# A fused sequence, attention and feed-forward kernel: z1's evacuation ahead of xn, larger tables, and denominators with heads on partitions

## The edit

Five things are changed. ScalarE evacuates z1 before it computes xn, takes the key exponentials in the middle of z3's evacuations and the query exponentials after z1, and runs an exponential of one column ahead of z3's rounding. VectorE takes the statistics of tile s+2 first in its step, and the second scan and the inversion between or around the two biases; GpSimd adds b2 later. The denominators are summed with the heads on partitions (16 x 128 instead of 128 x 16), inverted there, and spread over the channels by a product with the transposed head pattern; ScalarE's copy `den_out` and four transposes go. TensorE spreads them right after the second product. In the prologue the tables of pairs 16 to 63 are built in one call (before: 16 to 31, 32 to 47 and the rest), w2 is loaded in two halves by SyncE, and the weights' sums, transposes and roundings are reordered.

```diff
@@ sync, prologue
+            def load_w2(d0, d1):
+                sp.dma_start(w2_raw.rearrange("p (d f) -> p d f", d=DC)[:, d0:d1],
+                             w2.rearrange("(d p) f -> p d f", p=P)[:, d0:d1]).then_inc(w2_in, 16)
+            load_w2(0, 2)
...
             load_h(0, 0)
+            load_w2(2, 4)
@@ gpsimd, step
-                if has(s, 0):
-                    pool.wait_ge(xc_ready, s + 1)
...
-                    nc.gpsimd.tensor_tensor(h1[:, half, :], h1[:, half, :], b2_bc, ADD).then_inc(h1b_ready, 1)
                 if more:
...
                     powers(s + POOL_LEAD, 1 - half, 0)
                 if has(s, 1):
                     numerator(s + 1)
...
                     rstd(s, ve3, ve3_ready, rstd3, rstd3_ready)
+                if more:
+                    coefs(s + POOL_LEAD, 1 - half, 0)
                 if has(s, 1):
                     deviation2(s + 1)
+                if has(s, 0):
+                    pool.wait_ge(xc_ready, s + 1)
...
+                    nc.gpsimd.tensor_tensor(h1[:, half, :], h1[:, half, :], b2_bc, ADD).then_inc(h1b_ready, 1)
                 if more:
-                    coefs(s + POOL_LEAD, 1 - half, 0)
                     coefs(s + POOL_LEAD, 1 - half, 1)
@@ scalar, step (exps order: 0 is the keys, 1 the queries)
                     z3_out(s - 1, 0)
                 if has(s, 1):
-                    exps(s + 1, (1,))
+                    exps(s + 1, (0,))
                 if has(s, -1):
                     z3_out(s - 1, 1)
+                if has(s, 0):
+                    z1_out(s)
+                if has(s, 1):
+                    exps(s + 1, (1,))
                 if has(s, 2):
                     norm1_apply(s + 2, half)
-                if has(s, 0):
-                    z1_out(s)
...
                     gelu(s, 1)
-                if has(s, 1):
-                    den_out(s + 1)
-                if has(s, 0):
                     square3_of(s)
+                    nc.scalar.activation(exp_unused, eps, ACT.Exp)
                     z3_in(s)
-                if has(s, 2):
-                    exps(s + 2, (0,))
                 if has(s, 1):
                     norm2_apply(s + 1, 1 - half)
@@ vector
-                V.tensor_scalar(den_inv, ps_k[:, 0:HEADS], DEN_EPS, None, MAX).then_inc(den_clipped, 1)
+                V.tensor_scalar(den_inv, ps_k[0:HEADS, 0:P], DEN_EPS, None, MAX).then_inc(den_clipped, 1)
...
             def step(s, half, rows):
+                if has(s, 2):
+                    norm1(s + 2, half)
                 if has(s, 1):
                     key_map(s + 1)
                     running_sum(s + 1, 1)
+                    query_map(s + 1)
+                    query_sum(s + 1)
                     key_value(s + 1)
-                if has(s, 2):
-                    norm1(s + 2, half)
+                if has(s, 0):
+                    bias1(s, 0)
                 if has(s, 1):
                     running_sum(s + 1, 0)
-                    query_map(s + 1)
-                    query_sum(s + 1)
+                    invert(s + 1)
                 if has(s, 0):
-                    bias1(s, 0)
                     bias1(s, 1)
-                if has(s, 1):
-                    invert(s + 1)
                 if has(s, -1):
                     residual2(s - 1, 1 - half)
+                if has(s, 1):
+                    divide(s + 1)
                 if has(s, 0):
                     mean3(s)
                     norm3(s)
-                if has(s, 1):
-                    divide(s + 1)
...
-            tables(2 * TP, 4 * TP, second_tables)
+            ternary(0, 1)
+            tables(2 * TP, 8 * TP, second_tables)
...
-            tables(6 * TP, PAIRS, tables_ready, late_squares, 6 * TP, late_work)
+            tables(8 * TP, PAIRS, tables_ready, late_squares, 8 * TP, late_work)
@@ tensor
-                    ins = nc.tensor.matmul(ps_k[:, 0:HEADS], qs[:, k * P:(k + 1) * P], head_sum[:, k, :],
+                    ins = nc.tensor.matmul(ps_k[0:HEADS, 0:P], head_sum[:, k, :], qs[:, k * P:(k + 1) * P],
...
-                    ins = T(ps_q[:, k * P:(k + 1) * P], den_all[:, k * P:(k + 1) * P])
+                    ins = nc.tensor.matmul(ps_q[:, k * P:(k + 1) * P], head_spread[:, k * P:(k + 1) * P], den_inv,
+                                           start=True, stop=True)
...
                     second_product(s, (3,))
+                if has(s, 1):
+                    spread(s + 1)
                 if has(s, 2):
                     project(s + 2, "v", range(1, DC))
                 if has(s, 1):
-                    spread(s + 1)
-                if has(s, 2):
-                    project(s + 2, "k", range(0, 2))
-                if has(s, 1):
                     output_product(s + 1)
                 if has(s, 2):
-                    project(s + 2, "k", range(2, DC))
+                    project(s + 2, "k")
                     project(s + 2, "q", range(0, 2))
```

More of the change, by code:

```diff
@@ L109, in early_fusion_kernel @@
         FREE = 2 * FF + FF // 2
-        den_all = arena[:, 0, FREE:FREE + D]
+        head_spread = arena[0:HEADS, 0, FREE:FREE + D]
         xqT = arena[:, 0, FREE + D:FREE + D + D // 2].bitcast(bf16).rearrange("p (f n) -> p f n", f=DC)
@@ L122, in early_fusion_kernel @@
         b2_bc = arena[:, 1, 3 * FF + 3 * D:3 * FF + 4 * D]
-        LATE = (PAIRS - 6 * TP)
+        LATE = (PAIRS - 8 * TP)
         late_squares = arena[:, 0, 0:18 * LATE].rearrange("p (r l n) -> p r l n", r=2, l=9)
@@ L155, in early_fusion_kernel @@
         eps = col(21)
+        exp_unused = col(72)
         shift1, shift2 = col(22), col(27)
@@ L166, in early_fusion_kernel @@
         square3 = col(68)
-        den_inv = col(96, HEADS)
+        den_inv = arena[0:HEADS, 0, FREE + 11 * D // 2 + 64:FREE + 11 * D // 2 + 64 + P]
         ps_t = ctx.enter_context(nc.psum_tensor("bank0", [P, 512], f32))
@@ L207, in early_fusion_kernel @@
         den_done = sem("den_done"); den_clipped = sem("den_clipped"); dinv_ready = sem("dinv_ready")
-        spread_done = sem("spread_done"); den_all_ready = sem("den_all_ready")
+        spread_done = sem("spread_done"); heads_T = sem("heads_T"); head_spread_ready = sem("head_spread_ready")
         outT_ready = sem("outT_ready"); wout_done = sem("wout_done"); h1_ready = sem("h1_ready")
@@ L446, in step @@
                     coefs(4, 0, 1)
-                if has(s, 0):
-                    pool.wait_ge(xc_ready, s + 1)
-                    if is_static(s):
-                        pool.wait_ge(b2_in, 16)
-                    nc.gpsimd.tensor_tensor(h1[:, half, :], h1[:, half, :], b2_bc, ADD).then_inc(h1b_ready, 1)
                 if more:
-                    if is_static(s) and s == 1:
-                        pool.wait_ge(tables_ready, 2)
+                    if is_static(s) and s == 2:
+                        pool.wait_ge(tables_ready, 1)
                     powers(s + POOL_LEAD, 1 - half, 0)
@@ L462, in step @@
                     rstd(s, ve3, ve3_ready, rstd3, rstd3_ready)
+                if more:
+                    coefs(s + POOL_LEAD, 1 - half, 0)
                 if has(s, 1):
                     deviation2(s + 1)
+                if has(s, 0):
+                    pool.wait_ge(xc_ready, s + 1)
+                    if is_static(s):
+                        pool.wait_ge(b2_in, 16)
+                    nc.gpsimd.tensor_tensor(h1[:, half, :], h1[:, half, :], b2_bc, ADD).then_inc(h1b_ready, 1)
                 if more:
-                    coefs(s + POOL_LEAD, 1 - half, 0)
                     coefs(s + POOL_LEAD, 1 - half, 1)
@@ L489, in _ @@
             coefs(3, 1, 1)
-            pool.wait_ge(tables_ready, 1)
             powers(4, 0, 0)
@@ L507, in w_sum @@
                 raw, sem_in, unused = ((w1_raw, w1_in, abs_out1), (w2_raw, w2_in, abs_out2))[i]
-                if j == 0:
-                    act.wait_ge(sem_in, 16)
+                if j == 0 or (i == 1 and j == 2):
+                    act.wait_ge(sem_in, 16 + 8 * j * i)
                 if i or j:
@@ L595, in z3_in @@
                                          ).then_inc(z3_ready, 1)
[L597 to L602, removed]
             def square3_of(t):
@@ L653, in _ @@
                 w_sum(0, j)
-            act.wait_ge(wqkv_in, 16)
-            act.dma_start(w2_raw.rearrange("p (d f) -> p d f", d=DC),
-                          w2.rearrange("(d p) f -> p d f", p=P)).then_inc(w2_in, 16)
             for j in range(3):
@@ L660, in _ @@
             w_rescale(0, 3)
[L661 to L664, removed]
             w_sum(1, 0)
             w_sum(1, 1)
+            norm1_apply(0, 0)
+            xT_out(0)
+            w_evacuate(0, 0)
+            w_evacuate(0, 1)
+            w_sum(1, 2)
+            w_sum(1, 3)
             exps(0, (0,))
@@ L669, in _ @@
             w_evacuate(0, 3)
-            w_sum(1, 2)
             exps(0, (1,))
-            w_sum(1, 3)
             rows_out(1)
@@ L676, in _ @@
```

(42 more changed lines are left out.)

## The program it belongs to

```python
V = exp(dA_log[:, :, None] * arange(512))
rows = 2 * einsum('chn,hnl->chl', Ct, V).real          # 8 x 256 x 512
h = concatenate([rows, txt], axis=1)                   # 8 x 333 x 512
# attention on layernorm(h), 16 heads of 32
q, k, v = split(layernorm(h) @ w_qkv, 3); q, k = elu(q) + 1, elu(k) + 1
kv_t = decay * kv_(t-1) + k_t * v_t;  ks_t = decay * ks_(t-1) + k_t
den = clip(sum over the head (q * ks), 1e-6, None)
h = h + (q * kv / den) @ w_out
# feed-forward: 512 -> 2048 -> 512
z = gelu(quant(layernorm(h)) @ ternary(w1).T + b1)
y = layernorm(z) * gamma + beta
out = h + quant(y) @ ternary(w2).T + b2
# quant(x): scale = 127 / max|x| of the row, round(x * scale) / scale
```

## Baseline

| | |
|---|---|
| median of 3 runs | 846.58 us |
| the profiled execution: its own time | 848.34 us |
| its span | 846.6 us |
| busy: TensorE / its weight loads | 617.5 us (73%) / 457.0 us (54%) |
| busy: VectorE | 538.6 us (64%) |
| busy: ScalarE | 408.0 us (48%) |
| busy: GpSimd | 353.9 us (42%) |
| granted TensorE clock, mean | 0.867 of full speed |

### Profiler output for the unedited kernel

The page is one execution under the profiler, slowest core; times in us unless marked ns, Lnnn a source line. Parts: engine busy times, 40 slices in busy tenths (PEclk is TensorE's granted clock), DMA queues, the critical chain, the costliest instruction groups (busy, mean ns, idle before and its releaser), DMA issues.

```text
span 846.6 us, 12929 instructions
## 1 busy us (share of the span) xinstructions
PE 617.5 (73%) x4760; PEld 457.0 (54%) x4800; DVE 538.6 (64%) x811; ACT 408.0 (48%) x521; POOL 353.9 (42%) x381
## 2 busy tenths in 40 slices
PE   2238573968879779797797797976976969769653
PEld 1237372746657457475584565754745746548321
DVE  6977786557556666476566764755657647556843
ACT  1735562444456444554464445544644455345442
POOL 0256494675483764945747546022022020220110
PEclk8559695989889899898998998988989889889896
DMA  7920050001110101001000011010000000000000
GB/s 248 411 86 26 2 188 12 14 12 26 26 26 26 22 15 29 21 25 25 25 25 14 23 26 27 26 26 14 26 2 24 13 12 25 12 12 14 13 3 19
DMA packets 29538, 34.28 MB, mean 40 GB/s; under 512 B 18004, under 2 KB 19412, under 8 KB 28604
## 3 DMA queue, kind: packets, MB, share of 16 engines
q1 hardware_dynamic: 28396, 26.17, 10.7%
q10 hardware_dynamic: 1104, 7.60, 2.4%
HBM read 24.07 MB, written 10.96 MB: 41 GB/s over the span
## 4 chain that ended last, share of the span: by engine, by line
DVE 28%; PE 18%; issue 15%; ACT 11%; POOL 10%; POOLq 0%; ACTq 0%; DVEq 0%
PE bank_pair L1171 11%; DVE arena L944 6%; DVE small L948 5%; DVE arena L937 5%; ACT arena L594 3%; DVE arena L926 3%; POOL small L424 3%; POOL small L413 2%; PE bank L1143 2%; PE bank_qk L1181 2%; POOL small L419 2%; ACT arena L587 1%; ACT arena L569 1%; ACT L555 1%; PE bank L1041 1%
## 5 line engine op out<-in xcount | busy, mean ns | idle before, releaser
L1171 PE MATMUL bank_pair<-w1T,arena 128*128 128x512 bf16 x317 | 108.8, 493 | 121.5 <-ACT arena L587 118.7
L1143 PE MATMUL bank_qk<-xT,wqkv_sb 128*128 128x128 f32 x1344 | 164.5, 279 | 0.8 <-ACT xT L546 0.8
L1143 PEld LDWEIGHTS bank_qk<-xT,wqkv_sb 128*128 128x128 f32 x1344 | 159.5, 195 | 10.3 <-issue 10.2
L926 DVE SCALAR_TENSOR_TENSOR arena<-bank_pair,small,arena 128x1024 f32<-128x1024 f32 x42 | 53.9, 1284 | 168.6 <-PE bank_pair L1171 168.6
L1171 PEld LDWEIGHTS bank_pair<-w1T,arena 128*128 128x128 bf16 x336 | 37.7, 118 | 178.7 <-issue 108.9
L413 POOL TENSOR_TENSOR small<-small 128x1 f32<-128x1 f32 x42 | 25.2, 600 | 229.6 <-DVE small L906 148.1
L594 ACT ACTIVATE arena<-arena,small 128x1024 f32<-128x1024 f32 x42 | 49.9, 1234 | 126.5 <-DVE small L955 126.5
L424 POOL TENSOR_TENSOR small<-small 128x1 f32<-128x1 f32 x63 | 34.6, 549 | 176.7 <-DVE small L939 173.4
L1157 PE MATMUL bank<-w2T,arena 128*128 128x512 bf16 x315 | 80.9, 390 | 18.5 <-ACT arena L580 17.9
L1198 PE MATMUL bank<-wout_sb,arena 128*128 128x512 f32 x168 | 82.9, 639 | 13.8 <-DVE arena L896 13.0
L1143 PE MATMUL bank<-xT,wqkv_sb 128*128 128x128 f32 x672 | 84.3, 280 | 0.0
(11 more groups left out here) (159 smaller groups left out, 1173.2 us busy)
## 6 DMA issues: line engine op xcount, KB each, us to landing
h_sb<-token_rows SPq DMA_DIRECT2D x21, 256.0 KB
out_dram<-arena SPq DMA_DIRECT2D x20, 256.0 KB
arena<-in_L_ffn_w_dram SPq DMA_DIRECT2D x1, 4096.0 KB, 17.9
arena<-in_L_ffn_w_dram ACTq DMA_DIRECT2D x1, 4096.0 KB, 16.7
token_rows<-kst SPq DMA_DIRECT2D x16, 256.0 KB, 2.6
wqkv_sb<-in_L_attn_w_qkv_dram SPq DMA_DIRECT2D x1, 3072.0 KB, 25.0
token_rows<-in_txt_dram SPq DMA_DIRECT2D x1, 1232.0 KB
w1T<-in_x_dram SPq DMA_DIRECT2D x1, 1024.0 KB, 5.5
```

Source lines behind the costliest of these rows:

```text
L926: V.scalar_tensor_tensor(g_ff[:, part], pair[:, :], r1, b1_bc[:, part], MULT, ADD).then_inc(gpre_ready, 1)
L1143: ins = nc.tensor.matmul(bank[:, f * P:(f + 1) * P], wqkv_sb[:, k, w0 + f * P:w0 + (f + 1) * P], xT[:, k, :], start=(k == 0), stop=(k == D ...
L1171: ins = nc.tensor.matmul(ps_f[j % 2][:, :], xqT[:, k, :], w1T[:, k, 512 * j:512 * j + 512], start=(k == 0), stop=(k == DC - 1))
```

## Forecast, written ahead of the run

One serial chain per step of 34.2 us, not an engine, was taken as the bound. Saving 6 us in each of 21 steps, 126 us, and a few more from the prologue gave 716 us, range 688 to 762.

## On the chip

Faster: a run takes 15.9% less time than it did.

The changed kernel takes 712.01 us (median of 4 runs, 711.71 to 713.47) beside 847.33 us for the kernel before in the same runs: a ratio of 0.8408, with a 95% interval from 0.839 to 0.8426. The forecast was 716 us, 688 to 762.

The account below looks back on a forecast made before the run.

Parts of the forecast that it names:

- its sum: Loop step counted from z3's scale: z1's evacuation ends at 10.2 us and the first product starts there, 5.9 us earlier.
- The transposes: TensorE's transposes of z1: only near 9.4 us after the scale, as before, because other TensorE work comes first.
- Table load and key exponentials: ScalarE ahead of xc: the exponential's table loaded early, 1.28 us off the path, and key exponentials taken from in front.
- the tail: From the second bias's end, near 18 us, to the next scale: 9.4 us as before, plus a little for the division.
- steps without rows: Loop steps without GpSimd's row work: about 27 us, beside about 28 with rows.
- the serial chain: Each loop step of 34.2 us is bound by one serial chain, not by an engine.
- a few: Prologue: a few us saved, beside the loop's 126 us.
- The losses that were feared: Loop: VectorE's 23 us per step grow tighter, and GpSimd's deviation comes later.
- opposite case: GpSimd delays each deviation by as much as reordering saves, larger tables lengthen the prologue: 855 us; chance of slower 0.03.

## Review

### Why the prediction was right

**The main cause.** The change removes one wait that two in-order queues passed on. Before, the first product of the feed-forward part of tile s waited for ScalarE's evacuation of z1; that stood in ScalarE's queue behind xn of tile s+2; xn waited for statistics that VectorE took only after a key map, a scan and a product. The rows of before, from the statistics (L851) by way of GpSimd's deviation (L419) to xn (L562), directly ahead of the evacuation at 453.14:

```profile
448.68 0.68 DVE L851 BATCH_NORM_STATS2 small<-h_sb 128x6 f32<-128x512 f32 x1
...
451.64 0.76 POOL L419 TENSOR_SCALAR small<-small 128x1 f32<-128x1 f32 x1 [0.17 <-POOL small L424]
...
452.43 0.81 ACT L562 ACTIVATE xn<-h_sb,small 128x512 f32<-128x512 f32 x1 [5.84 <-POOL small L419]
```

TensorE idled 118.7 us for that evacuation in 19 steps; after the change 0.8 us is left of it. With both moves undone (evacuation behind xn, statistics late) and all else as changed, the kernel took 800.2 us instead of 712.0, and the wait was back with 84.5 us. That is 88.2 of the 135.3 us.

**Neither move does it alone.** With only the evacuation put back the kernel took 744.5 us, with only the statistics put back 741.6 us: 32.5 and 29.6 us, together 62.1, less than 88.2. With the evacuation's move alone made in the kernel before, 817.0 us: 30.2 us of gain. There TensorE started the first half of the product 6.1 us sooner and then, in the step that was read, idled 3.46 us for xn, whose transposes stand ahead of the second half in its own queue (78.5 us in 20 steps). The prediction named both moves and was right to count them together, but its sum had only ScalarE's queue in it: that late statistics would also hold TensorE, ahead of the second half, it did not say. An expectation made later, that the evacuation's move alone would bring most of the gain, failed by a factor of about three.

**Where z1 and the product come.** Times here count from z3's scale, the reciprocal on VectorE with which a step was taken to begin. The forecast had the evacuation end at 10.2 us and the second bias at 18 us; in a step with rows (407.80 to 436.50) they end at 9.2 and 17.6. The transposes, which the forecast left near 9.4 us, were done at 8.5. The evacuation started right behind them, 0.04 us later, where it had waited 6.0 us before. The Trainium skill (PSUM — Partial Sum Buffer, section Engine vs sequencer instructions) says of ScalarE, VectorE and GpSimd that their queues are strictly first in, first out. The trace agrees: in the kernel before, the input of the evacuation was there at about 447.1, and it started at 453.14, after xn at 452.43.

**Table load and key exponentials.** The forecast took 1.28 us of table load and the key exponentials from the path. With these put back the kernel took 730.7 us: 18.7 us, 0.8 us in a step with rows and 1.5 in one without, less than the 2.5 us of the three instructions. Part of them had been hidden, since xc waits for GpSimd's shift until 3.25 us after the scale anyway; xc came 1.65 us later without rows. In a step with rows the row product fills part of the rest: TensorE then waited 0.32 us ahead of the second product, without rows 1.33.

**The steps that missed, and nearly cancelled.** First, the tail. The forecast gave it "today's 9.4 us and a little". That is from the end of the second bias to the next scale. Without GpSimd's row work it is 9.4 us (557.65 to 567.09), but with it 11.1 us (425.38 to 436.50), because GpSimd's row work now runs while VectorE normalises z3: the powers beside the first of two long operations (L932), the coefficients beside the second (L939). The timeline of after, twice with row work and once without:

```profile
402.04 1.07 POOL L408 TENSOR_TENSOR kprod<-coef,tab 128x512 f32 x1
402.11 3.15 DVE L939 SCALAR_TENSOR_TENSOR arena<-arena,small 128x2048 f32<-128x2048 f32 x1 [0.66 <-POOL small L431]
403.07 3.12 POOL L409 TENSOR_TENSOR kprod<-coef,tab 128x512 f32 x1
...
426.66 1.27 POOL L397 TENSOR_TENSOR low<-kprod 128x512 f32<-128x512 f32 x1
...
426.85 3.22 DVE L932 SCALAR_TENSOR_TENSOR arena<-arena,small 128x2048 f32<-128x2048 f32 x1
...
562.20 2.35 DVE L939 SCALAR_TENSOR_TENSOR arena<-arena,small 128x2048 f32<-128x2048 f32 x1 [0.66 <-POOL small L431]
```

VectorE's operations last 3.22 and 3.15 us instead of 2.35 each, together the 1.7 us, and the GpSimd product beside the second 3.12 instead of about 1.07: each is held while the other runs. The Trainium skill (SBUF — State Buffer, section Who interferes with whom) states that a VectorE instruction with two inputs in SBUF contends with a GpSimd instruction that reads SBUF. The trace agrees: GpSimd's second product ends at 406.19, 0.93 us after VectorE's end at 405.26, so nearly all of its own 1.07 us came after VectorE had finished.

Second, steps without rows were put at 27 us and take 25.3 to 25.7. In such a step (567.09 to 592.67) TensorE is busy 25.32 of 25.58 us at a granted clock of 1.00, so its own work fills the step; the clock alone does not do it, for with the exponentials put back such a step took 27.08 us at the same clock, with TensorE busy 25.49. With rows TensorE is busy 27.88 of 28.70 us, where it was 27.89 of 34.19 before: the serial chain that the forecast rightly saw as the bound has given way to TensorE's own work. Third, the prologue was given "a few" us and saved 14.4 up to the first scale. With both moves undone 13.2 of it stayed (first scale at 150.06), so it belongs to the other changes: w2's sums are taken at 43.3 to 47.3 and 58.3 to 62.3 instead of 60.1 to 77.2, ahead of the attention of tile 0, and the last tables are done at 121.1 instead of 133.2. Which of these gave it was not tried. The loop was forecast at 126 us and gave about 121 (119.9 and 1.2); the prologue's surplus made it up. That the total came within 4 us of the forecast is in part luck.

**The losses that were feared.** The forecast feared a busier VectorE and a later deviation on GpSimd, and its opposite case had that deviation eat up the gain and the larger tables lengthen the prologue. VectorE, which was put at 23 us a step, is busy 24.24 of 28.70 us in a step with rows and 21.42 of 25.58 without; before, in a step with rows, it was 21.64 of 34.19. The deviation for xn is not later: it ends 10.3 us after the scale, where it ended at 14.5. The prologue became shorter.

**What the denominators are worth.** Nothing that could be seen: with the old form in the changed order the kernel took 709.6 us beside 712.0. ScalarE's copy and four transposes are spared, but VectorE's reciprocal takes 0.94 us on 16 x 128 where it took 0.25 us on 128 x 16, and in a step with rows it holds up the second bias. The timeline of after:

```profile
421.68 1.89 PE L1163 MATMUL bank_pair<-w1T,arena 128*128 128x512 bf16 x8
...
423.34 0.94 DVE L885 RECIPROCAL arena<-arena 16x128 f32<-16x128 f32 x1
```

The product ends at 423.57, and the bias starts at 424.21, behind the reciprocal. With the old form the steps with rows were 28.3 to 28.7 us in the profiled execution, with the new one 28.7 to 28.8. The times of the two kernels are too close to say more.

**What stays open.** The moves that were undone, with the 13.2 us of the prologue that stayed without them, make up 88.2 + 18.7 + 13.2 = 120.1 of 135.3 us. Since single moves do not add up here, the other 15 us are not assigned; the order of bias and scan on VectorE, GpSimd's later bias and TensorE's earlier spread were not tried by themselves.

### What to carry to other kernels

When an operation starts long after its input is there, look in its engine's queue for what stands in front of it, follow that one's wait to its source, and then look for the same source in the queues further down: here late statistics held first ScalarE and, with ScalarE freed, TensorE, and the gain came only when the order was right on both and the source itself came early. A function table can be loaded in idle time by an unused operation of one column (here 1.28 us of load and 0.20 us of operation, after which ScalarE still idled 6.2 us). Before another engine's work is moved into a gap, see what runs there: work that shares memory access with VectorE lengthened its longest operations by a third.

### What the runs showed of the hardware

- VectorE's and GpSimd's operations on SBUF held each other up: 3.15 and 3.22 us instead of 2.35 for 128 x 2048, and 3.12 us instead of about 1.07 for 128 x 512.
- TensorE's clock repaid the removed wait a second time. The eight matmuls of the first product's first half took 3.29 us after an idle time of 5.98 us (granted clock 0.50 for most of them) and 1.90 us without one (1.00); with 3.46 us of idle time moved ahead of the second half, that half was the slow one (six in 2.77 us at 0.50 against the first half's eight in 1.90 at 1.00).
- A reciprocal of the same 2048 values took 0.25 us with 16 to a partition and 0.94 us with 128 to a partition on 16 partitions.
